# Constant products between the dependent matmuls of the last group

## The edit

A new step warm*i* issues WARM[i] products of two constants, each 128 by 256, into a PSUM bank of its own turn; nobody reads them. Nine such steps are put into the matmul order of group 7, behind bonus, wkv1, wkv2, wkv3, gvar, wo, ln2_mean, ln2_var and fk. A semaphore counts each batch, so that the bank's next user waits for it. The order of all other steps stays.

```diff
+WARM = [10, 13, 10, 3, 7, 2, 4, 11, 2]
+USES.update({f"warm{_i}": [f"warm{_i}"] for _i in range(len(WARM))})
...
+for _i in range(len(WARM)):
+    DRAIN[f"warm{_i}"] = ("warm_full", _i + 1)
...
-    "seed4:7 read3:7 fv:6 wkv0:7 bonus:7 scan4:7 wkv1:7 spread2:7 seed5:7 rg_tanh:7 read4:7 fr_tanh:6 scan5:7 "
...
-    "gn_norm:7 gn_rstd:7 gn_out:7 gate:7 wo:7 x2:7 x2_sum:7 ln2_mean:7 ln2_cent:7 sq2_sum:7 ln2_var:7 store:6 "
-    "ln2_sq:7 ln2_rstd:7 ln2_norm:7 ln2_shift:7 fr:7 load_resid:7 fk:7 ln2_out:7 fv:7 store:7 fk_sq:7 fr_tanh:7 x3:7"
+    "seed4:7 read3:7 fv:6 wkv0:7 bonus:7 warm0:7 scan4:7 wkv1:7 warm1:7 spread2:7 seed5:7 rg_tanh:7 read4:7 fr_tanh:6 "
+    "scan5:7 spread3:7 seed6:7 spread4:7 spread5:7 read5:7 kv3:7 scan6:7 kv4:7 seed7:7 kv5:7 wkv2:7 warm2:7 kv6:7 "
+    "fk_sq:6 kv7:7 read6:7 scan7:7 read7:7 gn_sq:7 wkv3:7 warm3:7 add_y0:7 next_state:7 add_y1:7 spread6:7 ysq_sum:7 "
+    "gvar:7 warm4:7 spread7:7 gn_norm:7 gn_rstd:7 gn_out:7 gate:7 wo:7 warm5:7 x2:7 x2_sum:7 ln2_mean:7 warm6:7 "
+    "ln2_cent:7 sq2_sum:7 ln2_var:7 warm7:7 store:6 ln2_sq:7 ln2_rstd:7 ln2_norm:7 ln2_shift:7 fr:7 load_resid:7 fk:7 "
+    "warm8:7 ln2_out:7 fv:7 store:7 fk_sq:7 fr_tanh:7 x3:7"
...
+            def warm(i):
+                def step(g):
+                    hold(pe, "const_loaded", 16)
+                    hold(pe, "hsum_ready", 1)
+                    free(pe, f"warm{i}", g)
+                    for _ in range(WARM[i]):
+                        mm = nc.tensor.matmul(tile(f"warm{i}", g)[:, 0:D], const("mean"), const("head_sum"), start=True, stop=True)
+                    mm.then_inc(s["warm_full"], 1)
+                return step
...
+            steps.update({f"warm{i}": warm(i) for i in range(len(WARM))})
```

More of the change, by code:

```diff
@@ L86 @@
     xn2_ready=1, row2_ready=1, xa2_ready=2, sx2_ready=1, xr2_ready=2, xk2_ready=2, frt_ready=2, relu_ready=2, kk_ready=2,
-    gated_ready=2, x3_ready=2,
+    gated_ready=2, x3_ready=2, warm_full=0,
 )
```

## What the kernel has to compute

```python
def step(s, inp):                                  # scan over the 64 tokens
    k_l, v_l, w_l, r_l = inp
    a = k_l[..., :, None] * v_l[..., None, :]
    out = jnp.einsum('bhs,bhst->bht', r_l, faaaa * a + s)
    return a + w_l[..., None] * s, out
_, outs = jax.lax.scan(step, s0, seq)
y = outs.transpose(1, 0, 2, 3)
gm = jnp.mean(y, axis=-1, keepdims=True)
gv = jnp.mean((y - gm) ** 2, axis=-1, keepdims=True)
y = ((y - gm) * jax.lax.rsqrt(gv + EPS)).reshape(B, L, C) * gn_w + gn_b
x = x + y * g @ Wo.T
xc = _ln(x, ln2_w, ln2_b)
sxc = jnp.concatenate([state[:, i0][:, None], xc[:, :-1]], axis=1) - xc
xk2, xr2 = xc + sxc * fmaa_k, xc + sxc * fmaa_r
rr = jax.nn.sigmoid(xr2 @ fWr.T)
kk = jnp.square(jax.nn.relu(xk2 @ fWk.T))
return x + rr * (kk @ fWv.T)
```

## Where the time went without the edit

| | before |
|---|---|
| median of 3 runs (lowest, highest) | 1111.02 us (1107.42, 1113.35) |
| the profiled execution: its own time | 1112.29 us |
| the profiled execution: span | 1110.5 us |
| TensorE busy, share of the span | 960.7 us, 87% |
| VectorE busy, share of the span | 799.1 us, 72% |
| mean granted TensorE clock | 0.942 |
| chain that ended last, over 960 to 1110.5 us: dense products (L479) | 12.4% |
| the same chain: scans (L1227), means (L573) | 8.3%, 3.5% |

### Profiler output for the unedited kernel

How to read it: one execution, slowest core, us unless ns; L and a number is a source line. 1 busy time by engine, 2 the same in 40 slices (tenths; PEclk the granted TensorE clock), 3 DMA queues, 4 the chain that set the end, 5 groups by cost and what they waited for, 6 DMA issues and landing times. The chain is left out here.

```text
span 1110.5 us, 14545 instructions
## 1 busy us (share of the span) xinstructions
PE 960.7 (87%) x5032; PEld 476.4 (43%) x5032; DVE 799.1 (72%) x1062; ACT 610.1 (55%) x1677; POOL 422.6 (38%) x292
## 2 busy tenths in 40 slices
PE   6799799979998899979998899969899798978244
PEld 3645454435444543445445453434444453333011
DVE  1532549977886787965878779866996689969942
ACT  3854865497337864296634784287533884155022
POOL 0410472247242582237422463326530384235400
PEclk9899899999999999999998899989999999989567
DMA  7200144304341065123451054500750046206500
GB/s 299 70 1 1 49 57 66 62 37 53 57 65 48 1 95 78 21 68 44 60 90 48 1 67 51 104 1 2 113 79 0 2 68 88 39 8 87 76 0 19
DMA packets 28185, 60.37 MB, mean 54 GB/s; under 512 B 2928, under 2 KB 4048, under 8 KB 27728
## 3 DMA queue, kind: packets, MB, share of 16 engines
q1 hardware_dynamic: 28112, 59.45, 30.7%
HBM read 21.69 MB, written 4.19 MB: 23 GB/s over the span
## 5 line engine op out<-in xcount | busy, mean ns | idle before, releaser
L1351 POOL TENSOR_TENSOR st<-vb,k_sb 128x1008 f32<-128x1008 f32 x64 | 162.9, 2555 | 277.0 <-PE bank L706 188.5
L1319 POOL TENSOR_TENSOR work<-work,precip 128x512 f32<-128x512 f32 x128 | 132.8, 1063 | 290.9 <-DVE precip L1064 290.7
L805 ACT ACTIVATE work<-bank,nmax 128x128 f32<-128x128 f32 x512 | 179.1, 406 | 73.6 <-DVE nmax L1055 41.5
L1227 DVE TENSOR_TENSOR_SCAN st<-wsh,st 128x512 f32<-128x512 f32 x128 | 191.1, 1537 | 6.1 <-POOL st L1351 5.1
L805 ACT ACTIVATION_READ_ACCUMULATOR work<-bank,nmax 128x1 f32 x512 | 126.7, 247 | 0.0
L1329 POOL TENSOR_TENSOR ring<-ring,xa 128x512 f32<-128x512 f32 x80 | 100.8, 1291 | 55.0 <-DVE ring L1163 49.2
L479 PE MATMUL bank<-kT,wt 128*128 128x512 f32 x256 | 113.9, 596 | 2.0 <-DVE kT L1121 1.8
L479 PE MATMUL bank<-ring,wt 128*128 128x512 f32 x256 | 115.0, 597 | 0.1
L595 PE MATMUL bank<-work,wt 128*128 128x512 f32 x256 | 112.7, 595 | 0.0
L1055 DVE TENSOR_REDUCE nmax<-bank 128x4 f32<-128x512 f32 x128 | 79.3, 682 | 32.6 <-PE bank L535 32.5
L1238 DVE TENSOR_TENSOR st<-st,r_sb 128x1024 f32<-128x1024 f32 x64 | 98.7, 1554 | 0.5
(11 more groups left out here) (128 smaller groups left out, 1432.3 us busy)
## 6 DMA issues: line engine op xcount, KB each, us to landing
vb<-v_sb SPq DMA_DIRECT2D x128, 256.0 KB, 6.2
h<-in_tokens SPq DMA_DIRECT2D x8, 1024.0 KB, 5.6
x<-in_xres SPq DMA_DIRECT2D x8, 512.0 KB, 8.0
result<-xr SPq DMA_DIRECT2D x8, 512.0 KB, 7.3
wt<-in_weights SPq DMA_DIRECT2D x1, 2656.0 KB, 20.4
mask_i<-in_mask SPq DMA_DIRECT2D x8, 256.0 KB, 6.1
wt<-in_weights SPq DMA_DIRECT2D x1, 2048.0 KB, 14.8
wt<-in_weights SPq DMA_DIRECT2D x1, 1024.0 KB, 7.7
```

The lines of the kernel that those rows point to most:

```text
L805: e = nc.scalar.activation(prob[:, r, i, :], tile(f"score{ch}{r}", g)[:, i * KEYS:(i + 1) * KEYS], ACT.Exp, bias=nmax[:, ch % 2, r, i:i + ...
L1227: scan = nc.vector.tensor_tensor_scan(part(g, n)[:, j, :], wsh[:, c, :, :].rearrange("p b t -> p (b t)"), part(g, n)[:, j, :], 0.0, ALU.mu ...
L1319: nc.gpsimd.tensor_tensor(prob[:, r, :, :], prob[:, r, :, :], precip[:, ch % 2, r, :].unsqueeze(2).broadcast_to([P, CB * DC, KEYS]), ALU.m ...
L1351: nc.gpsimd.tensor_tensor(part(g, n).rearrange("p j (b t) -> p j b t", b=GB)[:, :, :, 1:T], spread[:, :, :, 0:T - 1], k_of, ALU.mult).then ...
```

## On the chip

Run time went down by 0.51%.

| | before | after |
|---|---|---|
| median of 20 runs each (lowest, highest) | 1111.83 us (1104.59, 1115.62) | 1106.62 us (1099.41, 1111.7) |
| ratio, 95% interval | | 0.9949 [0.9934, 0.9963] |
| profiled execution: span | 1110.5 us | 1097.6 us |
| TensorE busy | 960.7 us, 87% | 978.9 us, 89% |
| mean granted TensorE clock | 0.942 | 0.965 |

By the ratio the kernel is 0.51% faster, 5.7 us of 1111.83, with an interval from 4.1 to 7.3 us, although TensorE is busy for 18 us more. The quotient of the two medians, 5.2 us apart, is 0.9953; the interval holds both. The timeline of TensorE after (start, length, operation, idle time before it) answers to the earlier trace rows; the lines L764 are the constant products.

A forecast was written before the change was run, and what follows sets the result against it. It took the end of the kernel to be bound by one chain of products at the 0.50 clock; its terms gave 6.5 us, less half a microsecond, 6.0 saved: 1105.0 us, 8 in 10 between 1101.5 and 1110.0.

The forecast's parts named there:

- What the time hangs on: From 1058 us on: products on one chain run at clock 0.50 because TensorE idles; constant products keeping it up shrink them.
- last state product: wkv3, at the end of the scans: from 1.93 us, perhaps 0.5 us saved at full clock.
- output projection: wo, in the last group's chain: 5.79 to 3.7 us at full clock, 2.1 us saved.
- head variance: gvar, the product behind wkv3: 2.07 to 1.12 us at full clock, 0.95 us saved.
- fr: First product of the channel mixing: 5.67 to 3.7 us at full clock, 2.0 us saved.
- second variance: ln2_var, variance of the second layernorm: 2.08 to 1.12 us at full clock, 0.95 us saved.
- The allowance: Half a microsecond taken off the saving, as a gap of 2 to 4 us behind a batch may drop the clock once.
- The batches fit: Batches in the chain's gaps: 3, 7, 2, 4 and 11 products take 1.4, 3.2, 0.9, 1.8 and 5.1 us, each within its gap.
- The estimate of 0.46 us for one constant product: Each constant product in the gaps: half a 512-wide one, 3.68/8, so 0.46 us at full clock.
- The slower case: Chain's gaps: clock stays 0.50, constant products cost 0.92 us, batches overrun, about 1118 us; chance of slower 0.09.

## Afterwards

### Why the prediction was right, and where a size was off

The prediction was 1105.0 us, 6.0 saved, with half a per cent as the edge between faster and the same. Measured were 1106.62 us and a ratio of 0.9949 [0.9934, 0.9963], 5.7 us off 1111.83. The direction is clear of noise; on which side of half a per cent the kernel lies is not, and the forecast had said that it would come out almost on that edge.

**What the time hangs on.** The forecast said that at the end of the last group the products lie on one dependent chain, run at the granted clock of 0.50 because TensorE rests between them, and shrink if constant work keeps the clock up. That is the main cause of the gain, and it is shown. In the stretch from the last state product (wkv3) to the end the profiled execution went from 52.39 to 47.22 us; the output projection alone went from 5.79 to 3.70, both variances from about 2.08 to 1.12, with the granted clock at 1.00 where it was 0.50. With the same 62 constant products in the same places and banks, but 8 columns wide instead of 256, the clock stayed at 0.50 about the head variance, the projection took 5.40 us and each variance 2.07, and the time did not move beyond its interval (0.9991 [0.9967, 1.0015]). So it is neither the issuing nor the banks. Each trace is one execution, but they fall apart clearly: the stretch was 51.7 to 52.4 us in the kernel before, with the thin products, and with batches among the scans alone, and 45.5 to 47.9 us in the four executions with all nine batches, whose batch ahead of fr had 6, 11 or 15 products.

The Trainium skill, page "TensorE: Matmul & The Clock Gate", section "What's actually happening", puts it so: "the default state is throttled, and activity releases the throttle." The trace agrees: 0.50 about the head variance without the batches, 1.00 with them.

**The terms.** The forecast took off 0.95 us for the head variance, 2.1 for the projection, 0.95 for the second variance, 2.0 for fr (the first product of the channel mixing) and 0.5 for the last state product, less half a microsecond for one fall of the clock. Measured in the first profiled execution: 0.95, 2.09, 0.94, 0.28 and 0.87, with 0.04 behind the start of the last product (fv), 5.17 in all. Three terms were right to a few hundredths. The last state product was sized too low: 1.93 less 0.5 makes 1.4 us for it at the full clock, and it takes 1.06. The fr term was too high for that execution, where the clock fell inside fr and it took 5.40 us; in a second execution of the same kernel fr took 3.70, and the whole stretch was 45.57 us, 6.8 less than before. The allowance was the step that was mis-sized in kind: a fall inside fr cost 1.7 us in one execution and nothing in the other, not a steady 0.5. The 5.7 us of the ratio lie between the 5.2 and the 6.8 of the two executions. That 6.0 came so close to them is in part luck: how often the clock falls was not known, and the term that was too small made up for some of the fall.

**The batches fit.** The estimate of 0.46 us for one constant product held: eleven took 4.91 us, 0.45 each. The rests left were 1.14, 2.01, 0.65, 1.40 and 2.34 us, within 0.4 us of those worked out. No batch delayed the product behind it, and each began as the product ahead of it ended, so none waited for a bank.

**The slower case.** The forecast's way to about 1118 us was a clock that stays at 0.50, with every batch costing double and overrunning. It did not come. In the trial nearest to it, the first three batches (those among the scans) left out, the chain came to the batch of three at a clock of 0.50; that batch took 2.93 us for a gap of some 2.6, and the next product came 4.59 us after wkv3 against 4.56 before. Then the clock was up, and the batch of seven took 3.18 us as in the whole change. In that one execution a batch begun at the low clock cost a few hundredths, and the clock came up behind it, where without it the head variance had run at 0.50 throughout.

**What was not separated.** With the three batches among the scans alone the time was that of before (1.0002 [0.9982, 1.0021]): only wkv3 got shorter, and the clock was down again by the next product. With the six later ones alone the ratio was 0.9982 [0.9960, 1.0003], the stretch 48.38 us. In the traces the three do add to the six: from the start of the last state product to the start of the output projection it was 11.67 us before, 10.97 with the six alone, and 9.85 or 9.86 in all four executions with the nine, so 1.1 us of it come with the three, by one execution of the six alone. Whether this shows in the time, and how the 5.7 us divide, is not settled by intervals as wide as these. Nor is it known how often the clock falls inside fr. With 15 products ahead of fr in place of 11, a rest of 0.62 us, the stretch was 45.54 us and the ratio 0.9955 [0.9937, 0.9974], no better than the change.

**Reading the two traces.** Their spans differ by 12.9 us, over twice the gain. 7.3 us of it stand ahead of the first constant product, where the kernels do the same; a second execution of the changed kernel came to that place 6.2 us later than the first. Another 0.4 lie between the first state product of the last group and the last, and go mostly with a product ahead of the first batch (3.29 and 1.98 us). Whoever took the two spans for the result would have had it more than double.

### What to carry to other kernels

Where a dependent chain alternates short products with rests of a few microseconds, look at the granted clock of that stretch, not of the kernel (0.942 here, against 0.50 at the place): constant products in the idle time ahead of a variance product brought that product from 2.1 to 1.1 us. Size each batch to end just ahead of the product behind it, and count what is gained only in the stretch behind the first edit. Batches ahead of the chain alone bought nothing that could be measured; the clock has to be kept up to the product that counts.

### What the runs showed of the hardware

Behind a rest of 2 to 4.4 us without products the granted clock fell in some executions and not in others. The output projection (wo) behind 2.0 us took 3.70 us four times and 5.40 once, fr behind 2.34 us took 5.40 once and 3.70 twice. The third state product (wkv2) behind 4.38 us took 1.93 us in one execution, and behind 4.39 us 1.07 in another. Where fr took 5.40 us in the changed kernel, the clock was 1.00 over the whole rest and fell only inside the product. Behind 4.5 us and more every product of the last group began at the low clock.

The busy share of TensorE in the profile did not tell the clock: with constant products of 8 columns its records filled 6.00 of 6.00 us in a stretch among the scans, and the granted clock was 0.50 there. With 256 columns, in the same places, it was 1.00 about the head variance, where it was 0.50 with 8. The Trainium skill, page "TensorE: Matmul & The Clock Gate", section "What's actually happening", says of the rise to the full clock that the same kernel runs a different number of products before it from run to run. Here it is the fall that differs: fr took 5.40 and 3.70 us in the two profiled executions of the changed kernel.
